# Attention tower: probabilities divided by their sum ahead of their transposes, and values as the stationary operand of the weighing

**Profiler page.** The page is one execution under the profiler, slowest core; times in us unless marked ns, Lnnn a source line. Parts: engine busy times, 40 slices in busy tenths (PEclk is TensorE's granted clock), DMA queues, the critical chain, the costliest instruction groups (busy, mean ns, idle before and its releaser), DMA issues. The chain is left out here.

```text
span 5321.2 us, 100707 instructions
## 1 busy us (share of the span) xinstructions
PE 4811.7 (90%) x32560; PEld 3343.7 (63%) x32560; DVE 3388.5 (64%) x6482; ACT 2626.6 (49%) x5782; POOL 1831.7 (34%) x1348
## 2 busy tenths in 40 slices
PE   4699999599999999999999999999999968885999
PEld 2477777466666666666666666666666646664566
DVE  4566666477777777777777777777777756665222
ACT  1233333266666666666666666666666623333222
POOL 1000000154554555544444455445544413332000
PEclk8899999799999999999999999999999989887999
DMA  0000000311112111211121112111211020000000
GB/s 16 0 17 12 12 12 12 126 31 31 31 39 76 31 30 30 82 28 29 31 84 31 31 31 84 31 31 30 60 30 29 26 96 12 12 12 21 5 6 6
DMA packets 139150, 178.60 MB, mean 34 GB/s; under 512 B 27047, under 2 KB 116762, under 8 KB 137180
## 3 DMA queue, kind: packets, MB, share of 16 engines
q1 hardware_dynamic: 138332, 177.47, 11.4%
q0 software_dynamic: 768, 0.53, 0.0%
HBM read 99.01 MB, written 20.99 MB: 23 GB/s over the span
## 5 line engine op out<-in xcount | busy, mean ns | idle before, releaser
L1108 PE MATMUL lt_a<-lt_wqkv,lt_xsT 128*128 (+1 forms) x2304 | 1115.2, 607 | 47.3 <-DVE lt_out_tile L1557 46.0
L1627 POOL TENSOR_TENSOR lt_turn_s<-lt_raw,lt_rot_s 128x512 f32<-128x512 f32 x384 | 525.3, 1389 | 776.3 <-DVE lt_ss L1461 776.3
L1632 POOL TENSOR_TENSOR lt_rn<-lt_ss,lt_minus_half 128x16 f32<-128x16 f32 x192 | 654.9, 3411 | 0.0
L1108 PEld LDWEIGHTS lt_a<-lt_wqkv,lt_xsT 128*128 128x128 f32 x2304 | 393.1, 190 | 372.1 <-issue 361.7
L1108 PE MATMUL lt_o<-lt_w,lt_yT 128*128 128x341 f32 x1536 | 474.3, 451 | 1.2 <-ACT lt_yT L1389 1.2
L1339 ACT ACTIVATE lt_raw<-lt_a 128x512 f32<-128x512 f32 x384 | 228.1, 594 | 490.4 <-PE lt_a L1108 490.4
L1369 ACT ACTIVATE lt_sm<-lt_sm,lt_minus_max 128x128 f32<-128x128 f32 x1536 | 468.5, 391 | 0.6
L621 ACT ACTIVATE ma_probs<-ma_s,ma_bias 128x128 f32<-128x128 f32 (+7 forms) x256 | 189.6, 741 | 413.5 <-DVE ma_bias L568 413.5
L1108 PEld LDWEIGHTS lt_o<-lt_w,lt_yT 128*128 128x128 f32 x1536 | 284.7, 190 | 160.3 <-issue 46.1
L508 PE MATMUL ma_s<-kT_all,ma_qz 128*128 (+3 forms) x768 | 325.8, 536 | 37.7 <-ACT ma_probs L621 28.7
L1647 POOL TENSOR_TENSOR lt_rstd<-lt_ve,lt_minus_half 128x1 f32<-128x1 f32 x96 | 52.6, 548 | 876.8 <-DVE lt_ve L1520 876.8
(11 more groups left out here) (259 smaller groups left out, 10182.8 us busy)
## 6 DMA issues: line engine op xcount, KB each, us to landing
lt_v_back<-lt_v SPq DMA_DIRECT2D x192, 260.0 KB, 3.4
lt_wqkv<-in_ffn_wqkv SPq DMA_DIRECT2D x6, 3072.0 KB, 14.5
lt_xs<-tower_rows SPq DMA_DIRECT2D x192, 64.0 KB, 1.8
lt_x<-tower_rows SPq DMA_DIRECT2D x96, 128.0 KB, 2.0
tower_rows<-lt_out_tile SPq DMA_DIRECT2D x96, 128.0 KB, 1.7
ma_qz<-qT_all SPq DMA_DIRECT2D x64, 128.0 KB, 2.2
lt_w<-in_ffn_w SPq DMA_DIRECT2D x6, 1364.0 KB
lt_trig<-in_trig SPq DMA_DIRECT2D x48, 128.0 KB, 2.1
```

The lines of the kernel that those rows point to most:

```text
L1108: return nc.tensor.matmul(out, lhsT, rhs, start=start, stop=stop)
L1627: last = nc.gpsimd.tensor_tensor(turn_s[:, half, :, first:first + H2], raw[b][:, half, :, other:other + H2], rot_s[:, half, first:first + ...
L1632: nc.gpsimd.tensor_tensor(rn[:, half, :], ss[:, half, :], minus_half[:, :], ALU.pow)\
```

**Starting point.**

| what | us |
| --- | --- |
| median of three runs | 5325.87 |
| the profiled execution, time | 5322.98 |
| the profiled execution, span | 5321.2 |
| TensorE busy (PE) | 4811.7 (90%) |
| VectorE busy (DVE) | 3388.5 (64%) |
| ScalarE busy (ACT) | 2626.6 (49%) |
| GpSimd busy (POOL) | 1831.7 (34%) |
| 2000 to 3000 us, inside the tower: PE, DVE, ACT, POOL busy | 963.64, 714.31, 616.48, 495.95 |

**Reference program.**

```python
def local_attention(q, k, v):
    ...
    sim = jnp.einsum('bhwie,bhwje->bhwij', bq, bk2) * QK_SCALE
    sim = jnp.where(mask, -jnp.finfo(sim.dtype).max, sim)
    attn = jax.nn.softmax(sim, -1)
    out = jnp.einsum('bhwij,bhwje->bhwie', attn, bv2)
    return out.reshape(b, h, n, d)

def attn_layer(x, Wqkv, qs, ksc, Wo):
    ...
    out = local_attention(q, k, v)
    out = out.transpose(0, 2, 1, 3).reshape(b, n, INNER)
    return out @ Wo

def ffn_layer(x, g, bln, W1, b1, W2, b2):
    ...
    hg = xn @ W1 + b1
    a, gate = jnp.split(hg, 2, -1)
    return a * jax.nn.gelu(gate, approximate=False) @ W2 + b2

for i in range(DEPTH):
    x = attn_layer(shift_tokens(x), Wqkv[i], q_scale[i], k_scale[i], Wo[i]) + x
    x = ffn_layer(shift_tokens(x), ln_g[i], ln_b[i], W1[i], b1[i], W2[i], b2[i]) + x
```

**Modification.** The exponentials also return their row sums (`accum_out`). VectorE takes the reciprocals of the sums and multiplies the probabilities in place, 8 heads at a time (`scale_probs`), before TensorE transposes them. In the weighing the values of a head (128 x 64) become the stationary operand and the transposed probabilities the moving one, so the result comes out as the output projection needs it; the transposes of the result (`out_T`), VectorE's division while draining (`keep_o`) and the column of ones go. The contraction of the feed-forward moves from bank `a0` to bank `s0`. The three orders of `slot` change: TensorE runs the front's projection 4 ahead of the first transposes of probabilities and projection 5 ahead of the second; ScalarE evicts the raw keys (`keep_qk` 3) and runs the last exponentials ahead of the first evictions of probabilities; VectorE sums squares and turns by the cosine earlier.

```diff
         qT = [sb(f"qT{b}", [P, PAIRS, P]) for b in range(NB)]
         kT = [sb(f"kT{b}", [P, PAIRS, KEYS]) for b in range(NB)]
-        v = [sb(f"v{b}", [P, HEADS, HD + 1]) for b in range(NB)]
-        v_back = [sb(f"v_back{b}", [P, HEADS, HD + 1]) for b in range(NB)]
+        v = [sb(f"v{b}", [P, HEADS, HD]) for b in range(NB)]
+        v_back = [sb(f"v_back{b}", [P, HEADS, HD]) for b in range(NB)]
         x1 = [sb(f"x1{b}", [P, D]) for b in range(NB)]
...
         minus_max = sb("minus_max", [P, 2, 2, QUADS])
         pT = [sb(f"pT{j}", [P, 4, P]) for j in range(2)]
-        rec = [sb(f"rec{j}", [P, 4]) for j in range(2)]
-        o = sb("o", [P, HEADS, HD])
+        total = sb("total", [P, 2, 2, QUADS])
+        rec = sb("rec", [P, 2, 2, QUADS])
         oT = sb("oT", [P, OC, P])
...
                     pe.wait_ge(s["xT_kept"], nth("xT_kept", k))
                     pe.wait_ge(wqkv_in, 16 * ((u >> TILE_BITS) + 1))
-                    pe.wait_ge(s["out_added"], nth("out_added", k - 3) if not isinstance(u, int) or k >= 3 else 1)
                 pe.wait_ge(s[a_kept[j]], nth(a_kept[j], k, pos) - 1)
...
                     pe.wait_ge(s["turned"], nth("turned", k, g // 2))
                 if g < 2:
-                    pe.wait_ge(s["oT_kept"], nth("oT_kept", k - 1, g))
+                    pe.wait_ge(s["fT_kept"], nth("fT_kept", k - 2, g))
                     bank = p_bank[g]
                 else:
+                    if g == 2:
+                        pe.wait_ge(s["out_added"], nth("out_added", k - 2))
                     if g == 3:
...
             def probs_T(u, b, g):
                 k = 2 * u + b
-                pe.wait_ge(s["probs_ready"], nth("probs_ready", k, g))
+                pe.wait_ge(s["scaled"], nth("scaled", k, g // 2))
                 if g == 0:
...
                 last.then_inc(s["probs_T_full"], 1)
 
-            def weigh(u, b, g):
-                k = 2 * u + b
-                pe.wait_ge(s["probs_kept"], nth("probs_kept", k, g))
-                if g == 0:
+            def weigh(u, b, r):
+                k = 2 * u + b
+                pe.wait_ge(s["probs_kept"], nth("probs_kept", k, 2 * r + 1))
+                if r == 0:
                     for j in range(2):
                         pe.wait_ge(s[a_kept[j]], nth(a_kept[j], k, 2))
                     pe.wait_ge(v_back_in[b], v_landed(u, True))
-                if g < 2:
-                    pe.wait_ge(s["hidden_kept"], nth("hidden_kept", k - 1, 2 + g))
-                    pe.wait_ge(s["o_kept"], nth("o_kept", k - 1, 2 + g))
-                else:
-                    pe.wait_ge(s["o_kept"], nth("o_kept", k, g - 2))
-                for h in range(4):
-                    cols = slice(h * (HD + 1), (h + 1) * (HD + 1))
+                pe.wait_ge(s["hidden_kept"], nth("hidden_kept", k - 1, 2 + r))
+                pe.wait_ge(s["oT_kept"], nth("oT_kept", k - 1, r))
+                for i in range(QUADS):
                     for w, values in ((0, v_back[b]), (1, v[b])):
-                        rows = slice(WIN * w, WIN * w + WIN)
-                        last = mm(o_bank[g % 2][rows, cols], pT[g % 2][:, h, rows], values[:, 4 * g + h, :], True, True)
+                        for e in range(2):
+                            last = mm(o_bank[r][HD * e:HD * e + HD, i * P + WIN * w:i * P + WIN * w + WIN],
+                                      values[:, 2 * (QUADS * r + i) + e, :],
+                                      pT[i // 2][:, 2 * (i % 2) + e, WIN * w:WIN * w + WIN], True, True)
                 last.then_inc(s["weighed"], 1)
 
-            def out_T(u, b, j):
-                k = 2 * u + b
-                pe.wait_ge(s["o_kept"], nth("o_kept", k, 2 * j + 1))
-                pe.wait_ge(s["probs_kept"], nth("probs_kept", k, 2 + j))
-                pe.wait_ge(s["fT_kept"], nth("fT_kept", k - 1, j))
-                for i in range(4):
-                    c = 4 * j + i
-                    last = nc.tensor.transpose(p_bank[j][:, i * P:(i + 1) * P],
-                                               o[:, 2 * c:2 * c + 2, :].rearrange("p a d -> p (a d)"), ident[:, :])
-                last.then_inc(s["oT_full"], 1)
-
             def out_project(u, b):
                 k = 2 * u + b
                 pe.wait_ge(wo_in, 16 * ((u >> TILE_BITS) + 1))
-                pe.wait_ge(s["o_kept"], nth("o_kept", k, 2))
                 for j in range(2):
...
                     last.then_inc(s["ffT_full"], 1)
 
-            def contract(u, b, after_values):
-                k = 2 * u + b
-                if after_values:
-                    pe.wait_ge(s["even_kept"], nth("even_kept", k + 2, 2))
+            def contract(u, b, after_scores):
+                k = 2 * u + b
+                if after_scores:
+                    pe.wait_ge(s["s0_drained"], nth("s0_drained", k + 1, 1))
                 for c in range(FC):
                     if c % 4 == 0:
                         pe.wait_ge(s["fT_kept"], nth("fT_kept", k, c // 4))
-                    last = mm(a_bank[0][:, 0:D], fT[:, c, :], w2[:, c, :], c == 0, c == FC - 1)
+                    last = mm(s_bank[0][:, 0:D], fT[:, c, :], w2[:, c, :], c == 0, c == FC - 1)
                 last.then_inc(s["contracted"], 1)
 
             def slot(end, mid, front, ahead):
                 C, B, A, I = only(end), only(mid), only(front), only(ahead)
-                C(out_T, 0)
-                C(out_T, 1)
                 A(project, 0)
...
                 C(expand, 0)
                 C(expand, 1)
+                A(project, 4)
                 B(probs_T, 0)
                 B(probs_T, 1)
                 C(expand, 2)
                 C(expand, 3)
                 B(weigh, 0)
-                B(weigh, 1)
-                A(project, 4)
+                A(project, 5)
                 B(probs_T, 2)
                 B(probs_T, 3)
-                A(project, 5)
                 C(ff_T, real(mid))
-                B(weigh, 2)
-                B(weigh, 3)
                 I(input_T)
-                C(contract, real(front))
+                B(weigh, 1)
+                C(contract, real(mid))
 
...
                     act.sem_inc(act_gate, 1)
                 act.wait_ge(s[a_full[j]], nth(a_full[j], k, 2))
-                nc.scalar.activation(v[b][:, 8 * (g - 4):8 * (g - 4) + 8, 0:HD],
-                                     a_bank[j][:, :].rearrange("p (h d) -> p h d", d=HD), ACT.Copy)\
+                nc.scalar.activation(v[b][:, 8 * (g - 4):8 * (g - 4) + 8, :].rearrange("p h d -> p (h d)"),
+                                     a_bank[j][:, :], ACT.Copy)\
                     .then_inc(s[a_kept[j]], 1)
...
                 for i in range(QUADS):
                     tile = sm[:, r, e, i, :]
-                    last = nc.scalar.activation(tile, tile, ACT.Exp, bias=minus_max[:, r, e, i:i + 1])
-                    if e == 1 and i % 2 == 1:
-                        last.then_inc(s["probs_ready"], 1)
+                    last = nc.scalar.activation(tile, tile, ACT.Exp, bias=minus_max[:, r, e, i:i + 1],
+                                                accum_out=total[:, r, e, i:i + 1])
+                if e == 1:
+                    last.then_inc(s["probs_ready"], 1)
 
             def keep_probs(u, b, g):
                 k = 2 * u + b
-                act.wait_ge(s["weighed"], nth("weighed", k, g - 2) if g >= 2 else nth("weighed", k - 1, g + 2))
+                act.wait_ge(s["weighed"], nth("weighed", k, 0) if g >= 2 else nth("weighed", k - 1, 1))
                 act.wait_ge(s["probs_T_full"], nth("probs_T_full", k, g))
                 nc.scalar.activation(pT[g % 2][:, :, :].rearrange("p i t -> p (i t)"), p_bank[g % 2][:, :], ACT.Copy)\
                     .then_inc(s["probs_kept"], 1)
 
             def keep_oT(u, b, j):
-                act.wait_ge(s["oT_full"], nth("oT_full", 2 * u + b, j))
-                nc.scalar.activation(oT[:, 4 * j:4 * j + 4, :].rearrange("p i t -> p (i t)"), p_bank[j][:, :],
+                act.wait_ge(s["weighed"], nth("weighed", 2 * u + b, j))
+                nc.scalar.activation(oT[:, 4 * j:4 * j + 4, :].rearrange("p i t -> p (i t)"), o_bank[j][:, :],
                                      ACT.Copy).then_inc(s["oT_kept"], 1)
...
             def slot(end, mid, front, ahead):
                 C, B, A, I = only(end), only(mid), only(front), only(ahead)
-                C(keep_oT, 0)
-                C(keep_oT, 1)
                 A(keep_qk, 0)
...
                 B(exp, 0, 1)
                 B(exp, 1, 0)
+                A(keep_qk, 3)
+                B(exp, 1, 1)
                 B(keep_probs, 0)
                 B(keep_probs, 1)
-                B(exp, 1, 1)
-                A(keep_qk, 3)
                 C(gelu, 0)
                 C(gelu, 1)
+                A(keep_v, 4)
+                B(keep_oT, 0)
+                A(keep_v, 5)
                 B(keep_probs, 2)
                 B(keep_probs, 3)
-                A(keep_v, 4)
-                A(keep_v, 5)
```

(43 more changed lines are left out.)

**After the run.** Run time stayed within half a per cent, up by 0.29%.

The changed kernel takes 5342.36 us, the median of 10 runs (5336.15 to 5347.0), against 5326.0 us (5323.97 to 5330.26) before: a ratio of 1.0029, with a 95% interval of 1.0019 to 1.0039. It is slower by 0.3%, though TensorE, which sets the pace, has less to do. The profiled execution of the changed kernel has a span of 5333.9 us, 12.7 us over that of before.

A forecast was written before the change was run, and what follows sets the result against it. TensorE was taken to set the pace in the tower; 1.5 us saved plus 0.1 on the weighing against 2.5 paid made 0.8 to 1.0 us a unit, some 75 to 95 us over 96 units: 5395 us, range 5270 to 5480.

The forecast's parts named there:

- the direction: Whole kernel: chances given as slower 0.66, same 0.07, faster 0.27.
- The main cause: Between scores and transposes: a longer chain, with VectorE's division behind the exponentials, makes TensorE stop about 1.5 us.
- The saving: TensorE, per unit: eight transposes 1.04 us, output tile's wait 0.5, weighing 0.1; about 2.1 with the gating wait of 0.67.
- The exponentials' price: ScalarE: each exponential with its sum's accumulator read takes 0.51 to 0.6 us, adding 3.3 to 4.7 us a unit.
- The stop ahead of the first weighing: TensorE arrives near 2523, ScalarE's exponentials and evictions end near 2524: 1.0 us more stop a unit.
- The stop ahead of the first transposes: TensorE has one projection of 1.8 us to cover exponentials and division, ending near 2519.3: stops about 1.5 us.
- The gating wait: TensorE's wait in the feed-forward, 0.67 us before: stays at 0.7 us or more, since GELU follows later.
- The sum: Per unit: 1.5 us saved and 0.1 on the weighing, 2.5 paid, 0.8 to 1.0 net slower.

**Why the prediction was right about the direction and wrong about the size.**

It forecast 5395 us, 69 us slower; the kernel became 16 us slower, 5342.36 us. Its own sum, 0.8 to 1.0 us a unit over 96 units, gives 77 to 96 us, so the forecast was already set below it.

**The main cause** is as forecast in kind: the division was put between the exponentials and the transposes, and TensorE waits for it. The change saves TensorE 124.4 us of work and 46.0 us of waiting for the output tile, and pays 115.0 us of waiting for the divided probabilities and 67.2 us of added waiting for the gating products (VectorE's products in the feed-forward, which TensorE transposes). That these two waits hide a real saving is shown by running the changed kernel with the exponential's table loaded early and the gating products moved ahead of a sum of squares: computing the same, it took 5184.4 us, 2.6% under the kernel before. With neither sums nor division it took 5133.08 us. Not all of the 2.6% (142 us) is the change's: the kernel before was not run with these two edits. By the traces they could give it up to 33 us of waiting for the gating products (63.1 us in it, 29.8 us ahead of the same transposes once the products go first) and 0.4 us in every second slot (34.1 against 33.7).

**The saving**, forecast at 1.6 us a unit (eight transposes, the output tile's wait, 0.1 on the weighing; with the whole gating wait its terms make 2.2, where it said 2.1), was (124.4 + 46.0) / 96 = 1.77 us. This step held. No run had these parts alone; the number is the traces'.

**The exponentials' price** is the step that failed. The prediction took 0.51 to 0.6 us for one with its sum, adding the 207 ns of an accumulator read elsewhere in the kernel to the spacing or the full duration of an exponential. The trace shows 0.385 us: the read overlaps the exponential ahead of it and the next one, and costs 0.08 us over the 0.30 of before. Sixteen cost 1.3 us a unit, not 3.3 to 4.7. Leaving out the sums, which brings the 0.30 us back, gave 62 us, 0.65 us a unit, a part of it because VectorE's multiplication then fell between GpSimd's rotations in every second slot (1.25 us in place of 1.75).

**The stop ahead of the first weighing**, forecast at 1.0 us a unit, followed from that price and did not come: TensorE's idle time ahead of the weighing is 1.9 us in the whole tower, 0.6 of it behind ScalarE's evictions:

```profile
L1108 PE MATMUL lt_o<-lt_pT,lt_v_back 128*64 128x64 f32 x3024 | 195.7, 228 | 1.9 <-issue 0.6 <-ACT lt_pT L1359 0.6
```

But it lies close behind: with the division left out, TensorE stopped there for 2.0 us in every second slot, and the kernel still took 5281.22 us. Two chains run from the exponentials, VectorE's division to the transposes and ScalarE's evictions to the weighing; leaving out both the division and the sums gave 209 us, either alone 61 or 62. Of the 86 us between 209 and the sum of the two, some 38 are TensorE's lower clock in the run without the division alone, by its longer busy time.

**The stop ahead of the first transposes**, forecast at 1.5 us in every unit, was 1.2 us on average (115.0 over 94), but 0.60 and 1.82 in turn. That the size came out near is luck: with 0.385 us for an exponential the prediction's own steps end eight of them near 2516.1 and the division near 2517.9, before TensorE is through with its projection at 2518.05, and there is no stop (at its own price they give 1.25 us; it took 1.5 and named a slowing by GpSimd without a price). What made the stop lay elsewhere. In the slots of 0.60 VectorE began the reciprocals 0.36 us behind the last sum, and in both its multiplication took 1.70 to 1.75 us beside GpSimd's rotation, where the prediction had 1.27. And the prediction did not see that in every second slot ScalarE loads the exponential's table (1.28 us) ahead of the first one; the load was there before, but cost at most 0.4 us a slot (34.1 us with it, 33.7 without). Loading it early halved the wait, to 58.9 us, and took the kernel to 5280.22 us. The Trainium skill (ScalarE: Activation LUTs, "What ACT_TABLE_LOAD costs") gives 1283 ns for the load, as the trace does, and some 1380 ns of draining beside it; the trace shows no such drain here: 0.02 us behind the activation ahead of it the load starts, and 0.01 us behind it the exponential.

**The gating wait** was forecast at 0.7 us or more for the reason that GELU comes later; it became 1.39 us (130.3 over 94). The reason was another: VectorE's order. With the products ahead of the sum of squares the wait for them was gone but for 1.5 us, and the kernel took 5244.76 us, with GELU where it was. By the traces the same order costs more now because TensorE has 3.9 us of work between the expansion and these transposes, 5.8 before, a projection having gone ahead; no run has that projection put back. The Trainium skill (SBUF — State Buffer, "SBUF: two separate sides") says that a VectorE operation with two inputs in SBUF and a GpSimd operation that reads SBUF exclude each other. The trace agrees: a gating product took 1044 ns beside GpSimd's rotation and 507 ns when it went ahead of it.

**The sum**: forecast 1.6 saved and 2.5 paid a unit; measured 1.77 saved and (115.0 + 67.2) / 96 = 1.90 paid. Of the 0.77 us between 0.9 and 0.13 net, 1.0 is the weighing's stop that did not come, 0.3 the shorter stop ahead of the first transposes and 0.17 the larger saving; 0.70 of added gating wait, which the prediction left at its size of before, goes against them. So the direction was luck too: without that added wait, by the same account, the change would have saved 0.57 us a unit, some 55 us.

**What to carry to other kernels.**

Work taken from the engine that sets the pace counts only as far as the chains around it get no longer: before moving a step ahead of that engine's next operation, add up the chain from its last operand, with the loads of tables in it, in each of the alternating slots. Where taking one chain away gives little, look for a second one of the same length before calling the first harmless; only leaving out both showed it here. Order the products that the pace-setting engine waits for ahead of work that sets another engine going beside them.

**What the runs showed of the hardware.**

An accumulator read behind an exponential of 128 columns lasted 191 ns in the records and cost 0.08 us of ScalarE's time.

TensorE's granted clock was 1.00 from 1110 to 4200 us in the changed kernel, with its stops of up to 1.8 us. With the division left out, TensorE stopped for 2.0 us in every second slot; after about half of these stops (11 of some 20 from 1500 to 2860 us) the clock fell to 0.50, the 1.2 GHz level, and a projection took 3.30 us in place of 1.98. In all TensorE was busy some 38 us longer than in the changed kernel (4725.8 us against 4687.3), a part of what leaving out the division did not give; the other runs with the same number of its instructions lie between 4680.0 and 4703.4 us.
